# Scan phase of a language-model tower: the order of the u projections, convolution, silus and the dt product

**Trace summary.** One profiled execution on the slowest core, in us unless ns is written; L12 is line 12 of the kernel. 1 busy time (PEld: TensorE's weight loads), 2 busy tenths in 40 slices (PEclk: granted clock), 3 DMA queues, 4 the chain that ended last, 5 costly groups with the idle time before them and its releaser, 6 DMA issues. The chain is left out here.

```text
span 4154.3 us, 63909 instructions
## 1 busy us (share of the span) xinstructions
PE 3591.4 (86%) x23104; PEld 2809.2 (68%) x23167; DVE 2390.1 (58%) x5772; ACT 2202.4 (53%) x3846; POOL 2005.3 (48%) x1823
## 2 busy tenths in 40 slices
PE   6699999996777577767999999999999599999998
PEld 5355555564555366655777777777777488888887
DVE  2577777774666577763544455445554476345554
ACT  1355555664555466654555545555555244456664
POOL 4666777740223155542433443334433365717775
PEclk9799999998888799987999999999999799999999
DMA  4455555552221211111000000000000243534442
GB/s 76 97 119 117 123 121 117 117 117 60 65 62 61 72 36 41 41 46 39 11 11 11 21 11 11 11 16 17 11 11 6 103 151 112 65 101 146 165 142 86
DMA packets 191474, 285.27 MB, mean 69 GB/s; under 512 B 24929, under 2 KB 172456, under 8 KB 182456
## 3 DMA queue, kind: packets, MB, share of 16 engines
q1 hardware_dynamic: 173800, 211.84, 20.3%
q0 software_dynamic: 17360, 69.34, 5.4%
HBM read 189.32 MB, written 93.39 MB: 68 GB/s over the span
## 5 line engine op out<-in xcount | busy, mean ns | idle before, releaser
L717 DVE CUSTOM_DVE_ANT_0 att_masked<-att_ps_s,att_mask_wide 128x512 f32<-128x512 f32 (+3 forms) x1024 | 453.4, 484 | 136.8 <-PE att_ps_s L835 109.6
L595 ACT ACTIVATE att_weights<-att_ps_t 128x512 f32<-128x512 f32 x640 | 365.4, 598 | 202.6 <-PE att_ps_t L852 201.8
L2793 ACT ACTIVATE moe_hid<-moe_ps_hid,moe_b_col 128x512 f32<-128x512 f32 x264 | 181.7, 688 | 303.6 <-PE moe_ps_hid L85 303.6
L83 PE MATMUL moe_ps_out<-moe_w_hi,moe_hid_hi 128*128 128x256 f32 x1056 | 303.0, 287 | 31.4 <-DVE moe_hid_lo L2908 31.3
L2908 DVE TENSOR_TENSOR moe_hid_lo<-moe_hid,moe_hid_hi 128x512 fp32r<-128x512 f32 x264 | 201.0, 766 | 183.1 <-ACT moe_hid_hi L2796 179.6
L85 PE MATMUL moe_ps_out<-moe_w_hi,moe_hid_lo 128*128 128x256 f32 x1056 | 299.3, 283 | 0.0
L84 PE MATMUL moe_ps_out<-moe_w_lo,moe_hid_hi 128*128 128x256 f32 x1056 | 298.6, 283 | 0.0
L850 PE MATMUL att_ps_t<-att_q_rows,att_k_rows 98*128 98x512 bf16 (+3 forms) x1024 | 278.1, 311 | 1.2 <-ACT att_weights L595 1.2
L835 PE MATMUL att_ps_s<-att_k_rows,att_q_rows 96*128 96x512 bf16 (+3 forms) x1024 | 255.0, 311 | 18.5 <-DMA att_k_rows<-att_heads 15.1
L1916 POOL TENSOR_TENSOR ssm_a_tri_hi<-ssm_triangles,ssm_a_hi 128x512 fp32r<-128x512 f32 x128 | 142.8, 1115 | 242.9 <-DVE ssm_a_lo L2177 154.3
L1407 POOL TENSOR_TENSOR ffn_sq_acc<-ffn_sq_acc,ffn_hid_sq 128x512 f32<-128x512 f32 x112 | 158.1, 1412 | 180.1 <-ACT ffn_hid_sq L1462 177.4
(11 more groups left out here) (395 smaller groups left out, 11335.0 us busy)
## 6 DMA issues: line engine op xcount, KB each, us to landing
att_heads<-att_head_split SPq DMA_DIRECT2D x64, 384.0 KB, 2.5
att_k_rows<-att_heads SPq DMA_DIRECT2D x192, 128.0 KB, 7.4
att_q_rows<-att_heads SPq DMA_DIRECT2D x32, 384.0 KB, 4.6
h<-att_h SPq DMA_DIRECT2D x16, 512.0 KB, 5.8
att_q_rows<-att_heads SPq DMA_DIRECT2D x32, 256.0 KB, 5.4
attended<-att_xb SPq DMA_DIRECT2D x16, 512.0 KB, 2.9
mlp_x<-attended SPq DMA_DIRECT2D x16, 512.0 KB, 5.8
mlp_res<-h SPq DMA_DIRECT2D x16, 512.0 KB, 5.2
```

Source lines behind the costliest of these rows:

```text
L83: pe.matmul(out, w_hi, x_hi, start=first, stop=False, skip_group_check=shared_bank)
L595: act.activation(weights[:, n % PT_SLOTS, :], ps_t[:, n % BANKS_T, :], ACT.Exp).then_inc(exp_done, 1)
L717: done = dve.tensor_tensor_reduce(masked[:, n % 3, at:at + size], bank[:, at:at + size], mask_wide[:, SEQ - size:SEQ], 1.0, -3.0e38, ALU.a ...
L2793: act.activation(hid[:, h % RING, :], ps_hid[:, h % RING, :], ACT.Relu, bias=b1_col[:, n % 3, k:k + 1])
```

**Old kernel.**

| | us |
|---|---|
| median of 3 runs (lowest to highest) | 4160.19 (4158.6 to 4165.61) |
| profiled execution, its own time | 4156.06 |
| its span in the trace | 4154.3 |
| TensorE busy, whole kernel | 3591.4 (86%) |
| VectorE, ScalarE, GpSimd busy | 2390.1, 2202.4, 2005.3 |
| scan phase: first and last projection copied to u_pad | 1895.3 and 3156.1 |

**Reference program.**

```python
def step(h, inp):                       # one token; 8 heads of 64, state of 64
    x_t, dt_t, B_t, C_t = inp
    A_bar = jnp.exp(A[None, :] * dt_t)[..., None, None]
    h = A_bar * h + dt_t[..., None, None] * B_t[:, :, None, :] * x_t[..., None]
    y_t = jnp.einsum('bhpn,bhn->bhp', h, C_t) + D[None, :, None] * x_t
    return (h, y_t)
...
x, z = jnp.split(layernorm(hidden) @ in_proj_w.T, 2, axis=-1)
x = silu(causal_conv4(x) + conv_b)      # u in the kernel, 512 wide
dt = softplus(x @ dt_w.T + dt_b)
Bm, Cm = x @ B_w.T, x @ C_w.T
h_final, y = jax.lax.scan(step, h0, (x, dt, Bm, Cm))
output = (layernorm(y) * silu(z)) @ out_proj_w.T    # added to hidden
```

**Change tried.** In the scan, the next sequence's input is turned and its u projections are made right after u's own token-major tiles, ahead of c and the last output; its copies to u_pad, its convolution and its silus follow in the same place on ScalarE and VectorE. The input's norm and normalisation move forward with it. The last y, between its turning and its gating, lies in b_tok and u_end instead of u_pad. The low half of u is made during the scan, and the dt product stands ahead of the last half's product with the values. The product for a new state waits for its own tile of b_tok, where one wait ahead of the scan stood for all of them. The hunks left out only drop an unused argument of `conv`.

```diff
@@ -1738,14 +1738,14 @@
         ahead = uses("turn", FB, "dve") + uses("u", IB, "act")
         b_uses, c_uses = uses("b", IB, "act"), uses("c", IB, "act")
         y_uses, out_uses = uses("y", IB, "act"), uses("out", TT // 2, "dve")
-        tok_uses = uses("u_tok", TT, "act") + uses("b_tok", TT - 1, "act")
+        u_tok_uses, b_tok_uses = uses("u_tok", TT, "act"), uses("b_tok", TT - 1, "act")
         z_uses, old_uses = uses("z", IB, "act"), uses("y_old", TT - 1, "dve")
         scan_uses = (z_uses[0:1] + old_uses[0:1] + z_uses[1:2] + old_uses[1:2] + z_uses[2:3] + old_uses[2:3]
                      + z_uses[3:4])
-        first = [("first_" + use, reader) for use, reader in b_uses + c_uses + tok_uses + ahead + scan_uses]
-        each = b_uses + y_uses + c_uses + out_uses + tok_uses + ahead + scan_uses
+        first = [("first_" + use, reader) for use, reader in b_uses + u_tok_uses + ahead + c_uses + b_tok_uses + scan_uses]
+        each = b_uses + y_uses + u_tok_uses + ahead + c_uses + out_uses + b_tok_uses + scan_uses
         closing = ([("last_" + use, reader) for use, reader in y_uses + out_uses])
-        end = b_uses + y_uses + c_uses + out_uses + tok_uses + old_uses + closing
+        end = b_uses + y_uses + u_tok_uses + c_uses + out_uses + b_tok_uses + old_uses + closing
         ring = Ring(ctx, nc, "ssm_ps", 2, ahead + z_uses + first, each, end, skipped=each)
 
         def at(s, use):
@@ -1759,6 +1759,10 @@
         def of_tail(s, use):
 
             return (s, "last_" + use, True) if s == SEQS - 1 else at(s + 1, use)
+
+        def gated_row(f):
+
+            return b_tok[:, f, :] if f < TT - 1 else u_end[:, :]
 
         def after(s):
 
@@ -1908,6 +1912,8 @@
             norm(0)
 
             def step(s, slot, last):
+                if not last:
+                    norm(s + 1)
                 wait(pool, a_split, s, 1)
                 for i in range(HALVES):
                     c, h = i // 2, i % 2 * HALF
@@ -1916,8 +1922,6 @@
                         pool.tensor_tensor(tri[:, i % 2], triangles[:, 0, :].unsqueeze(1).broadcast_to([P, HALF, P]),
                                            per_head(part[:, c, h:h + HALF], P), ALU.mult).then_inc(a_tri_done.sem, 1)
                     if i == 1:
-                        if not last:
-                            norm(s + 1)
                         for k in range(TT):
                             wait_read(pool, ring, *at(s, f"u_tok{k}"))
                             pool.tensor_tensor(heads(u_dt[:, k, :]), heads(u_tok[:, k, :]), per_head(dt[:, k, :]),
@@ -1927,6 +1931,8 @@
                         wait(pool, decays_done, s, 2)
                         wait(pool, u_dt_done, s, c)
                         wait(pool, state_summed, s, c - 1)
+                        if s:
+                            wait(pool, g_split, s - 1, IB)
                         pool.tensor_tensor(heads(u_end[:, :]), heads(u_dt[:, c - 1, :]), per_head(decay_end[:, c - 1, :]),
                                            ALU.mult).then_inc(u_end_done.sem, 1)
                     if h:
@@ -1979,8 +1985,6 @@
                     wait_filled(act, ring, *place)
                     if s is not None:
                         wait(act, conv_part, s, (m + 1) * (CONV - 1))
-                    if s:
-                        wait(act, g_split, s - 1, m + 1)
                     act.activation(u_pad[:, m, PAD:], ps[:, ring.bank(*place), :], ACT.Copy)
                     act.activation(u[:, m, :], ps[:, ring.bank(*place), :], ACT.Identity, bias=conv_b[:, m:m + 1],
                                    scale=conv_w[:, m, CONV - 1:CONV]).then_inc(ring.free["act"], 1)
@@ -2002,12 +2006,12 @@
 
             def y_turned(s):
                 for f in range(IB):
-                    take(of_tail(s, f"y{f}"), u_pad[:, f, PAD:], ACT.Identity, bias=ln_w[:, 1, f:f + 1],
+                    take(of_tail(s, f"y{f}"), gated_row(f), ACT.Identity, bias=ln_w[:, 1, f:f + 1],
                          scale=ln_w[:, 0, f:f + 1])
 
             def gated_hi(s, f):
                 wait(act, g_gated, s, f + 1)
-                act.activation(g_hi[:, f, :], u_pad[:, f, PAD:], ACT.Copy).then_inc(g_hi_done.sem, 1)
+                act.activation(g_hi[:, f, :], gated_row(f), ACT.Copy).then_inc(g_hi_done.sem, 1)
 
             def pair_state(s, c):
                 wait(act, state_done, s, c + 1)
@@ -2040,27 +2044,33 @@
                     take(at(s, f"b{m}"), bT[:, m, :], ACT.Copy)
                 if s:
                     y_normalise(s - 1)
-                for m in range(2, IB):
-                    take(at(s, f"b{m}"), bT[:, m, :], ACT.Copy)
+                take(at(s, "b2"), bT[:, 2, :], ACT.Copy)
+                if not last:
+                    normalise(s + 1)
+                take(at(s, "b3"), bT[:, 3, :], ACT.Copy)
                 if s:
                     y_turned(s - 1)
+                for c in range(TT):
+                    take(at(s, f"u_tok{c}"), u_tok[:, c, :], ACT.Copy)
+                if s:
+                    for f in range(IB):
+                        gated_hi(s - 1, f)
+                if not last:
+                    turn(s)
+                    pad_in(s)
                 wait(act, sums_done, s, 1)
                 act.activation(decays[:, :, :, :], sums[:, :, :, :], ACT.Exp).then_inc(decays_done.sem, 1)
                 wait(act, sums_done, s, 2)
                 act.activation(decay_end[:, :, :], to_end[:, :, :], ACT.Exp).then_inc(decays_done.sem, 1)
                 for m in range(IB):
-                    if s:
-                        gated_hi(s - 1, m)
                     take(at(s, f"c{m}"), cT[:, m, :], ACT.Copy)
                 if not last:
-                    normalise(s + 1)
-                for c in range(TT):
-                    take(at(s, f"u_tok{c}"), u_tok[:, c, :], ACT.Copy)
+                    for m in range(IB):
+                        silu(s, m)
+                if s:
+                    wait(act, g_split, s - 1, IB)
                 for c in range(TT - 1):
                     take(at(s, f"b_tok{c}"), b_tok[:, c, :], ACT.Copy)
-                if not last:
-                    turn(s)
-                    pad_in(s)
                 for i in range(HALVES):
                     wait(act, log_decay_summed, s, i + 1)
                     wait(act, y_summed, s, i - 1)
@@ -2071,8 +2081,6 @@
                         m = (2, 5, 7).index(i)
                         take(at(s, f"z{m}"), z[:, 1 - slot, m, :], ACT.Copy)
                 if not last:
-                    for m in range(IB):
-                        silu(s, m)
                     take(at(s, f"z{IB - 1}"), z[:, 1 - slot, IB - 1, :], ACT.Copy)
                     for m in range(IB):
                         gate(s, m, 1 - slot)
@@ -2127,11 +2135,11 @@
             def gated(s, f):
                 wait_read(dve, ring, *of_tail(s, f"y{f}"))
                 wait(dve, z_done, s, f + 1)
-                dve.tensor_tensor(u_pad[:, f, PAD:], u_pad[:, f, PAD:], z[:, s % 2, f, :], ALU.mult).then_inc(g_gated.sem, 1)
+                dve.tensor_tensor(gated_row(f), gated_row(f), z[:, s % 2, f, :], ALU.mult).then_inc(g_gated.sem, 1)
 
             def gated_low(s, f):
                 wait(dve, g_hi_done, s, f + 1)
-                dve.tensor_tensor(g_lo[:, f, :], u_pad[:, f, PAD:], g_hi[:, f, :], ALU.subtract).then_inc(g_split.sem, 1)
+                dve.tensor_tensor(g_lo[:, f, :], gated_row(f), g_hi[:, f, :], ALU.subtract).then_inc(g_split.sem, 1)
 
             def add_out(s):
                 for pair in range(TT // 2):
@@ -2182,19 +2190,20 @@
                 if s:
                     for f in range(IB):
                         gated(s - 1, f)
+                if s:
+                    for f in range(IB):
+                        gated_low(s - 1, f)
+                if not last:
+                    turn(s)
+                    for m in range(IB):
+                        conv(s, m)
+                if s:
+                    add_out(s - 1)
                 wait(dve, decays_done, s, 1)
                 for r in range(2):
                     part = slice(r * HD, (r + 1) * HD)
                     by_pair = decays[part, 1].rearrange("p t (q r) -> p t q r", r=2)
                     dve.tensor_copy(decay_state[part, :, :], by_pair[:, :, :, r]).then_inc(decay_state_done.sem, 1)
-                if s:
-                    for f in range(IB):
-                        gated_low(s - 1, f)
-                    add_out(s - 1)
-                if not last:
-                    turn(s)
-                    conv(s, 0)
-                    conv(s, 1)
                 wait(dve, decay_state_done, s, 2)
 
                 def scores_of(i):
@@ -2250,12 +2259,7 @@
                             if c < TT - 1:
                                 decay_old_state(c)
                         if not last:
-                            if i == 1:
-                                conv(s, 2)
-                            if i == 3:
```

(34 more changed lines are left out.)

**Predicted.** TensorE was taken to bound the scan. Terms 4.1 + 2.0 - 1.35 - 1.35 - 1.4 - 0.8 gave +1.2 us a sequence, times 15 +18 us, so 4175 us; range 4115 to 4215 us.

**After the run.** The kernel now needs 1.6% more time.

| | before | after |
|---|---|---|
| median, us | 4160.69 (4158.6 to 4165.61) | 4229.05 (4223.05 to 4232.86) |
| profiled execution's span, us | 4154.3 | 4230.8 |
| one sequence of the scan, us | 85.3 | 89.9 |
| of it, TensorE idle | 5.1 | 9.6 |
| of it, lost to the half clock while busy | 5.1 | 5.0 |

The kernel became 1.64% slower: the ratio to the time before is 1.0164, 95% interval 1.0152 to 1.0176, or 68 us. The last three lines are worked out from windows of 1 us over 12 sequences: idle is length less busy time, the clock's cost is busy time times one less the granted clock. What is left of a sequence, 75.1 and 75.3 us, is the matmuls at full clock, and it didn't change. Fifteen sequences at 4.6 us more are 69 us, the whole loss.

A forecast was written before the change was run, and what follows sets the result against it.

The forecast's parts named there:

- TensorE is the limit, its gaps and its slow clock are what can be won.: Whole scan: TensorE busy 973.86 of 1036 us, about 79 us a sequence, leaving only its gaps and slow clock to win.
- The wait of the dt product for the silus, 1.35 us, goes, and nothing takes its place.: Ahead of the dt product: TensorE's wait for the silus was to vanish, winning 1.35 us a sequence.
- The 2.0 us of gaps at the scan's start shrink to 0.65.: Before decay products and scores: gaps of 1.3 and 0.7 us shrink, 0.65 us kept because GpSimd's next triangle is not ready.
- The 1.4 us of slow clock behind them: Behind the gaps at the scan's start: the half-clock loss of about 1.4 us a sequence was to go too.
- A gap of 4.1 us ahead of the u projections.: Ahead of the next u projections: TensorE waits 4.1 us a sequence for VectorE's four g_lo and two turned-input subtractions.
- A g_lo takes 0.69 us: On VectorE: each g_lo subtraction was put at 0.69 us, in a chain of 0.6 + 6 x 0.69 = 4.8 us.
- 2.0 us of slow clock behind that gap.: At the u projections behind the new gap: slow projections were to add 2.0 us a sequence.
- Of dt's 3 us of clock loss 0.8 come back.: At the dt product, still 32 tiny matmuls in one stretch: only 0.8 of 3 us of clock loss was to be won.
- the clock terms: Per sequence: 2.0 us added behind the new gap, 1.4 us won at the scan's start and 0.8 us at dt.
- The best case that was named: New gap only 2 us without slow clock, dt at full clock: about 5 us less a sequence than forecast, near 4105 us.

**Why the prediction had the direction and missed the size.**

The main cause of the 68 us is two new costs, each about as large as the loss. First, the u projections now stand directly behind the turned input, and TensorE waits 5.6 us in each sequence for its low half, because on VectorE the four subtractions for the low half of the last sequence's gated output (g_lo) come first; with the turned input ahead of them the kernel took 4147.6 us in place of 4229.05. Second, the dt product, moved forward, joins the scan's small matmuls, behind which the clock falls, and TensorE then waits for ScalarE at the head of the next step; with dt back in its old place, and nothing else, it took 4156.6 us, with 2.0 us less of idle time and 2.6 us less of clock loss in a sequence. With both put right it took 4089.3 us, 72 us less than before the change. So the rest of the move is a gain, and the two costs ate it and 68 us more.

Step by step:

- *TensorE is the limit, its gaps and its slow clock are what can be won.* Right: in every run a sequence was 75 to 76 us of matmuls plus the idle time and the clock's cost. The sequence was read as 79 us; it was 85.3.
- *The wait of the dt product for the silus, 1.35 us, goes, and nothing takes its place.* The wait went. The step that failed is the second half: nothing was set against it, and TensorE now waits 1.7 us in a sequence, at the head of the next step, for ScalarE to copy the last z projection and b's first tile. The silus of z and the softplus with their three table loads stand ahead of that second copy, and no dt product stands between any more to cover the first. With three of z's silus set earlier the second of these waits went, and 25 us.
- *The 2.0 us of gaps at the scan's start shrink to 0.65.* They shrank to 0.8, for the reason given, GpSimd's triangle. The 1.4 us of slow clock behind them went too; it had cost 1.7.
- *A gap of 4.1 us ahead of the u projections.* The mechanism was right and the size off: 5.6 us. The term mis-sized is the g_lo subtraction, put at 0.69 us. Three of four have a median of 1.52 us, because GpSimd's products now run beside them. With GpSimd held back until they were done they took 0.69 us, the gap was 3.6 us and the kernel 39 us faster. The Trainium skill, GPSIMD Engine Reference, section Key points, says that GpSimd shares its SBUF interfaces with VectorE and contends with VectorE instructions that have two SBUF inputs. The trace agrees: g_lo has two such inputs.
- *A g_lo takes 0.69 us*, read where GpSimd was idle. The trace of the kernel before already held another price. VectorE's convolution taps, which have two SBUF inputs too, took 0.75 us as a median and up to 1.53 us, and GpSimd's products up to 1.49 us in place of 1.04; each of the 60 taps of over 1.3 us had a GpSimd product beside it for most of its time, and none of the 117 under 0.8 us had one for more than a tenth of its time:

```profile
L2120 DVE SCALAR_TENSOR_TENSOR ssm_u<-ssm_u_pad,ssm_conv_w,ssm_u x192: 737/752/1526, 1898.1 to 3179.2; 128x512 f32<-128x512 f32 x192
L1935 POOL TENSOR_TENSOR ssm_u_tok<-ssm_u_tok,ssm_d_all x64: 1037/1048/1489, 1952.4 to 3251.1; 128x512 f32<-128x512 f32 x64
```

- *2.0 us of slow clock behind that gap.* Right: with dt in its old place this is the only slow stretch left in the sequences looked at, and it cost 2.4 us a sequence.
- *Of dt's 3 us of clock loss 0.8 come back.* About right as a number: before, this loss was 3.4 us, and in the changed kernel what is left beside the gap's is 2.6. As a choice of what matters it was wrong, since nearly all of it was there to be had: with dt behind the last z projection and no wait ahead of it, dt ran at full clock and nothing was lost behind it.

In the sum, +1.2 us a sequence was forecast and +4.6 measured. The gap's missing 1.5 and the b waits' 1.7 us are nearly all of the difference; the clock terms came out nearly as forecast, -0.1 us in place of -0.2. The best case that was named, a gap of 2 us with no slow clock behind it and dt at full clock, near 4105 us, is about what the kernel with both costs put right came to (a gap of 1.4 us, 4089.3 us), though with the dt product back in its old place.

Unresolved is what exactly brings the clock down at dt. The order with dt behind the last z projection kept it up in all of 13 sequences while the gap of 5.6 us was there, and with that gap cut to 1.4 us the clock fell about 1 us behind dt in 8 of 13. So the order is part of it and not all.

**What to carry to other kernels.**

A product that is moved forward brings its whole supply chain with it: count what already stands ahead of it in the queues of the engines that feed it, and give it the first place there, or the gap moves with it. Before an idle wait is removed, look at which other engine catches up in it. And take the duration of an operation from a place where the same engines work beside it, not from a quiet one: a maximum twice the median, in a row of the same kind, is the sign to look for.

**What the runs showed of the hardware.**

- A subtraction of two 128x512 float32 tiles in SBUF on VectorE took 0.69 us alone and 1.52 us beside GpSimd products of the same size. GpSimd paid too: the products that ran beside it took 1.49 us in place of 1.04, which the median of all of them (1.04 us) hides. Two subtractions with one input in PSUM took 1.30 us together beside the same products, and 1.28 us without.
- TensorE can be busy all the time and yet fall from 2.4 to 1.2 GHz. In the changed kernel it did so in every sequence looked at, at the end of 32 matmuls of 8 columns or right behind them, when these followed directly on the 64- and 128-column ones of the scan (granted clock 0.50, TensorE busy 2.00 of 2.00 us). With six of 512 columns between, the same 32 matmuls ran at 1.00 in all of 13 sequences, and behind them the clock stayed up in one kernel and fell in 8 of 13 sequences of another. The Trainium skill, TensorE: Matmul & The Clock Gate, Part 1, says that activity releases the throttle. The traces bear this out only in part, as TensorE's records were busy without a break when the clock fell.
- A gap of 5.6 us had the half clock behind it in every sequence looked at. One of 1.4 us in the same place, followed by 512-column matmuls, had none in 13 sequences of one kernel and had it in 2 of 13 of another. Before the change 1.35 us of idling followed by the dt product brought it in all of 12 sequences.
